# One instead of two tiles of nodes counted and summed by kind in a relational graph network, with VectorE's counting units ahead of its product copies

### Which function is being tuned?

```python
def _rgcn_layer(x, W, root, bias, src, dst, seg):          # seg = edge_type * N_NODES + dst
    agg = jax.ops.segment_sum(x[src], seg, num_segments=N_REL * N_NODES)
    agg = agg.reshape(N_REL, N_NODES, -1)
    return jnp.einsum('rnd,rde->ne', agg, W) + x @ root + bias

h = x
for l in range(N_LAYERS - 1):
    h = jax.nn.relu(_rgcn_layer(h, weights[l], roots[l], biases[l], src, dst, seg))
h = jax.nn.sigmoid(_rgcn_layer(h, weights[-1], roots[-1], biases[-1], src, dst, seg))
x = _layernorm(x + h)                                       # dst = min(6250 * u ** 2, 49999), sorted
```

### What was edited?

KT goes from 2 to 1: the second tile becomes a window in all three layers (its rows are gathered), there are 64 counting units instead of 128 and half of the dense blocks. No window of layer 0 has four units any more; the first 32 have two, and the other 16 have none. The x windows go from 16 to 8, with the products of x shared out among them as 16, six times 4, and 1. VectorE empties the root product right after the next h, and builds the first unit's one-hot matrices ahead of the product copies. ScalarE issues the last stores of h and of the products ahead of the last counts.

```diff
--- before.py
+++ after.py
@@ -46,7 +46,7 @@
 F16 = mybir.dt.float16
 BF16 = mybir.dt.bfloat16
 
-KT = 2
+KT = 1
 PAIR = 2
 UNITS = KT * P // PAIR
 BATCH = 2
@@ -60,7 +60,7 @@
 PACK = 10
 XNODES = 16
 XWINDOWS = KT * P // XNODES
-XPARTS = (8, 4, 4) + 12 * (2,) + (1,)
+XPARTS = (16,) + 6 * (4,) + (1,)
 
 
 def relational_graph_layers(nc, x, src, dst, edge_type, weights, roots, biases, out):
@@ -89,7 +89,8 @@
     PER_GROUP = GROUP // STAGE
     BLOCKS = T // BLOCK
     FAR_T = BLOCK - NEAR
-    MANY = (UNITS - BATCH * (T - KT)) // BATCH
+    MANY = max(0, UNITS // BATCH - (T - KT))
+    BUILT = KT + UNITS // BATCH - MANY
     ROW_X = T + 1
     PLANS = T + 1 + XWINDOWS + 1
     FIRST_X = T - sum(XPARTS)
@@ -101,8 +102,8 @@
         if l == 0:
             for j in range(KT):
                 made.append(("tile", j, j, j + 1))
-            made.append(("build", 2, KT, KT + MANY))
-            made.append(("build", 1, KT + MANY, T))
+            made += [run for run in (("build", 2, KT, KT + MANY), ("build", 1, KT + MANY, BUILT),
+                                     ("plain", None, BUILT, T)) if run[2] < run[3]]
             return made
         for g in range(GROUPS):
             made.append(("dense", g, s, s + BLOCKS))
@@ -392,7 +393,7 @@
 
         def stages_before(s):
 
-            n = s - KT
+            n = min(s, BUILT) - KT
             return max(0, 2 * n if n <= MANY else n + MANY)
 
         def walk(eng, l, item, done=None):
@@ -658,7 +659,7 @@
                             next_store(l, s - 3, tile_of(l, s, t, 3))
                     if kind == "build" and not isinstance(s, int):
                         flush(s - 2, g)
-                    elif kind == "build" and s - 2 >= KT:
+                    elif l == 0 and isinstance(s, int) and KT <= s - 2 < BUILT:
                         flush(s - 2, None)
                     if kind == "dense":
                         load_block(l, g, s, s0, 0)
@@ -674,15 +675,16 @@
 
             for l in range(L):
                 walk(act, l, item)
-                if l == 0:
-                    flush(T - 2, None)
-                    flush(T - 1, None)
                 if l < L - 1:
                     h_store(l, T - 2, TILE[l][T - 2])
                     next_store(l, T - 3, TILE[l][T - 3])
                     h_store(l, T - 1, TILE[l][T - 1])
                     next_store(l, T - 2, TILE[l][T - 2])
                     next_store(l, T - 1, TILE[l][T - 1])
+                if l == 0:
+                    for s in (T - 2, T - 1):
+                        if s < BUILT:
+                            flush(s, None)
             for s in range(T, T + 3):
                 last_steps(s, None)
             act.wait_ge(o_stored, 16 * T)
@@ -724,15 +726,16 @@
             V.tensor_scalar(xv["is_window"][:, :], part_no[:, :], float(XWINDOWS), None, ALU.is_lt)
             V.tensor_scalar(xv["is_last"][:, :], part_no[:, :], float(XWINDOWS - 1), None, ALU.is_ge)
             V.tensor_scalar(base[:, :], node_no[:, :], float(P), None, ALU.mult)
+            V.tensor_scalar(unit_key[:, :], node_no[:, 0:UNITS], float(PAIR * COUNT), None, ALU.mult)
 
             V.tensor_scalar(v["some"][:, :], part_no[:, :], float(KT + MANY), 2.0, ALU.is_lt, ALU.mult)
-            V.tensor_scalar(xv["some"][:, :], part_no[:, :], float(XPARTS.count(8)), 4.0, ALU.is_lt, ALU.mult)
-            V.tensor_scalar(xv["many"][:, :], part_no[:, :], float(XPARTS.count(8) + XPARTS.count(4)), 2.0, ALU.is_lt, ALU.mult)
-            link(V.tensor_scalar(xv["share"][:, :], part_no[:, :], float(XWINDOWS - XPARTS.count(1)), 1.0, ALU.is_lt, ALU.add))
+            link(V.tensor_scalar(xv["least"][:, :], part_no[:, :], 0.0, float(XPARTS[-1]), ALU.mult, ALU.add))
             V.tensor_scalar(v["least"][:, :], v["some"][:, :], 2.0, None, ALU.add)
-            link(V.tensor_tensor(xv["same"][:, :], xv["some"][:, :], xv["many"][:, :], ALU.add))
-            V.tensor_tensor(xv["least"][:, :], xv["same"][:, :], xv["share"][:, :], ALU.add)
-            V.tensor_scalar(unit_key[:, :], node_no[:, 0:UNITS], float(PAIR * COUNT), None, ALU.mult)
+            for w in range(XWINDOWS - 1):
+                if XPARTS[w] > XPARTS[w + 1]:
+                    link(V.tensor_scalar(xv["some"][:, :], part_no[:, :], float(w + 1), float(XPARTS[w] - XPARTS[w + 1]),
+                                         ALU.is_lt, ALU.mult))
+                    link(V.tensor_tensor(xv["least"][:, :], xv["least"][:, :], xv["some"][:, :], ALU.add))
             link(V.tensor_scalar(part_1[:, :], part_no[:, :], 1.0, None, ALU.add))
             V.tensor_scalar(shift[:, :], node_no[:, 0:P], part_1[:, 0:1], None, ALU.is_equal)
             V.scalar_tensor_tensor(v["is_window"][:, :], part_no[:, :], float(T), past[:, :], ALU.is_lt, ALU.mult)
@@ -906,13 +909,15 @@
                 first, end, chunk, twice = window(dve, t)
                 used = dve.snap(x_steps + steps * l + twice + (PAIRS - 1))
                 second = dve.snap(first + 2)
+                builders = units() if units else ()
+                parts = max(1, len(builders))
                 before()
                 quad(first, first, chunk, used, t, dst_t)
+                if builders:
+                    builders[0][0]()
                 after_first()
-                builders = units() if units else ()
-                parts = max(1, len(builders))
                 for i in range(parts):
-                    if builders:
+                    if builders and i:
                         builders[i][0]()
                     with dve.Fori(cut(dve, second, end, i, parts), cut(dve, second, end, i + 1, parts), 2) as g:
                         quad(g, first, chunk, used, t, dst_t)
@@ -937,10 +942,12 @@
                     dve.wait_ge(h_stored, n * 16)
                 V.tensor_scalar(h_sb[:, :], z_sb[:, :], 0.0, None, ALU.max).then_inc(h_ready, 1)
 
-            def empty_products(n):
+            def empty_root(n):
                 dve.wait_ge(r_stored, n * 16)
                 dve.wait_ge(r_ready, n + 1)
                 V.tensor_copy(rstage[:, :], ps_root[0]).then_inc(r_taken, 1)
+
+            def empty_products(n):
                 for half in range(2):
                     dve.wait_ge(y_stored[half], n * 16)
                     for k in range(half * HG, (half + 1) * HG):
@@ -1016,6 +1023,8 @@
                 def before():
                     if not isinstance(s, int) or s >= 1:
                         next_h(l, s - 1)
+                    if not isinstance(s, int) or s >= 2:
+                        empty_root((l + 1) * T + (s - 2))
 
                 def after_first():
                     after_products(l, s)
@@ -1072,7 +1081,9 @@
             for l in range(L - 1):
                 walk(dve, l, item, take_group)
                 next_h(l, T - 1)
+                empty_root((l + 1) * T + T - 2)
                 after_products(l, T)
+                empty_root((l + 1) * T + T - 1)
                 empty_products((l + 1) * T + T - 1)
             for half in range(2):
                 dve.wait_ge(y_stored[half], 16 * T * L)
```

### Where does the old version spend its time?

The page is one execution under the profiler, slowest core; times in us unless marked ns, Lnnn a source line. Parts: engine busy times, 40 slices in busy tenths (PEclk is TensorE's granted clock), DMA queues, the critical chain, the costliest instruction groups (busy, mean ns, idle before and its releaser), DMA issues.

```text
span 6163.6 us, 96948 instructions
## 1 busy us (share of the span) xinstructions
PE 5118.0 (83%) x16394; PEld 3020.7 (49%) x16395; DVE 2258.0 (37%) x5167; ACT 506.8 (8%) x1506; POOL 3923.8 (64%) x4072
## 2 busy tenths in 40 slices
PE   7999888888888888886789999998867788899665
PEld 4555444444444444443455555555544454455443
DVE  5111455554454444442233333334422222233333
ACT  2222100000000000000000000000000111111111
POOL 1554577665556555537777666667767777677676
PEclk9999988888888888888899999999988899999887
DMA  5554344444344444434566667755544556566343
GB/s 184 171 171 162 116 125 140 145 145 134 128 148 146 149 140 139 142 119 141 169 181 188 192 197 215 219 152 166 171 139 143 165 172 187 174 205 202 113 118 109
DMA packets 619556, 974.13 MB, mean 158 GB/s; under 512 B 198081, under 2 KB 443469, under 8 KB 619469
## 3 DMA queue, kind: packets, MB, share of 16 engines
q0 software_dynamic: 195072, 532.94, 29.8%
q10 hardware_dynamic: 410612, 428.87, 20.9%
q1 hardware_dynamic: 13785, 11.32, 0.6%
HBM read 728.76 MB, written 244.03 MB: 158 GB/s over the span
## 4 chain that ended last, share of the span: by engine, by line
PE 51%; POOL 20%; issue 14%; DMA 4%; DVEq 4%; DVE 4%; ACTq 3%; ACT 1%; POOLq 0%; SPq 0%
PE bank L1172 21%; POOL gath L483 20%; PE bank L1112 14%; PE bank L1271 8%; PE bank L1240 4%; DMA gath<-ytab,rowslot 3%; PE bank L1105 2%; DVE key_hot L979 2%; DVEq L373 1%; PE bank L1252 1%; DVEq L977 1%; ACTq L342 1%; ACTq L608 1%; DMA gath<-in_x,rowslot 1%; DVE low_hot L977 1%
## 5 line engine op out<-in xcount | busy, mean ns | idle before, releaser
L483 POOL DMA_INDIRECT gath<-ytab,rowslot x3744 | 3615.0, 966 | 1844.4 <-issue 1089.0
L1172 PE MATMUL bank<-gath,hot 128*128 x9328 | 2635.5, 434 | 599.0 <-SPq L461 507.9
L1172 PEld LDWEIGHTS bank<-gath,hot 128*128 128x128 f32 x9328 | 1906.7, 214 | 1307.3 <-issue 1022.2
L872 DVE SCALAR_TENSOR_TENSOR hot<-node_no,base,dst_t 128x256 f32<-128x256 f32 x2142 | 1022.1, 486 | 1992.8 <-PE bank L1172 1952.6
L1112 PE MATMUL bank<-w_sb,h_t 128*128 128x512 f32 x2352 | 1036.9, 594 | 0.0
L1271 PE MATMUL bank<-dense 128*128 128x512 f32 x1568 | 707.8, 606 | 33.0 <-DMA dense<-htab 33.0
L1112 PEld LDWEIGHTS bank<-w_sb,h_t 128*128 128x128 f32 x2352 | 449.3, 191 | 502.6 <-issue 481.6
L1240 PE MATMUL bank<-key_hot,low_hot 128*128 x1136 | 333.5, 402 | 328.0 <-DVE key_hot L979 315.9
L571 ACT COPY rowslot<-rows_t x936 | 181.1, 193 | 4589.4 <-PE bank L1172 3959.4
L483 POOL DMA_INDIRECT gath<-in_x,rowslot x320 | 306.0, 956 | 371.6 <-ACT rowslot L552 283.7
L1271 PEld LDWEIGHTS bank<-dense 128*128 128x128 f32 x1568 | 298.4, 194 | 396.9 <-issue 356.8
(11 more groups left out here) (208 smaller groups left out, 1057.7 us busy)
## 6 DMA issues: line engine op xcount, KB each, us to landing
ytab<-ystage ACTq DMA_DIRECT2D x294, 512.0 KB, 3.6
gath<-ytab,rowslot POOLq DMA_INDIRECT x3744
dense<-atab ACTq DMA_DIRECT2D x56, 1024.0 KB, 6.9
atab<-dense ACTq DMA_DIRECT2D x64, 784.0 KB
dense<-atab ACTq DMA_DIRECT2D x56, 768.0 KB
dense<-htab ACTq DMA_DIRECT2D x56, 512.0 KB, 8.3
dense<-htab ACTq DMA_DIRECT2D x56, 384.0 KB
rtab<-rstage ACTq DMA_DIRECT2D x147, 128.0 KB
```

The costliest lines, as they stand in the source:

```text
L483: pool.indirect_dma_start(out=gath[:, i, :], out_offset=None, in_=table, in_offset=bass.IndirectOffsetOnAxis(ap=rowslot[:, i:i + 1], axis= ...
L872: V.scalar_tensor_tensor(hot[:, 2 * j:2 * j + 2, :], node_no[:, :].unsqueeze(1).broadcast_to([P, 2, P]), base[:, ds(row, 1)], given[:, col ...
L1172: made = mm(acc[:, 0:D], lhsT=hot[:, i, :], rhs=gath_flat[:, ds(of[i], D)], start=False, stop=False)
```

### How long did it take before?

| | us |
|---|---|
| median of 3 executions | 6147.15 (6138.27 to 6148.37) |
| the profiled execution, its own time | 6165.71 |
| its span | 6163.6 |
| PE busy, of the span | 5118.0 (83%) |
| POOL (gathers) busy | 3923.8 (64%) |
| DVE busy | 2258.0 (37%) |
| ACT busy | 506.8 (8%) |

### Faster or slower?

Faster: a run takes 3.8% less time than it did.

The changed kernel takes 5911.99 us (median of 4 executions, 5909.09 to 5915.21) against 6146.74 us: 0.9621 of the time before, with a 95% interval of 0.9604 to 0.9638. That is 235 us or 3.8% less. The profiled execution has a span of 5913.1 us.

The account below looks back on a forecast made before the run. It took TensorE to bound the start, TensorE and its waits for counting units layer 0, and GpSimd's gathers layer 2. Terms -55 - 270 + 25 + 105 = -195 gave 5,950 us, range 5,840 to 6,070.

Parts of the forecast that it names:

- Layer 0, forecast -270: Layer 0: less counting and waiting give -310, but 1,344 gathers need 1,700 us and some windows stay with TensorE, so -270.
- about 310 us for the halved counting: Layer 0: fewer counting matmuls, waits for VectorE and opening and closing matmuls, less 55 us for added sums, give -310.
- its terms for the step to one tile: Layer 0: 130 of 333 us of counting matmuls, half of 316 us waits, about 50 opening and closing, less 55.
- the remaining half of the waits: Layer 0: some of the other half of 316 us goes, as the first unit's matrices come ahead of the product copies.
- The start, forecast -55: Start, bound by TensorE: 96 gathers fewer, at 0.28 us of TensorE for each of two matmul records, -55 us.
- Layer 1, forecast +25: Layer 1: loses half of 354 us of dense matmuls that kept gathers back; gathers now need 1,700 of 1,730 us, +25.
- layer 2, forecast +105: Layer 2: nothing to hide its added gathers behind, +122 us, less some 20 us of stalls behind dense blocks, +105.
- these 20 us: Layer 2: some 20 us of stalls behind dense blocks, taken off the 122 us for added gathers.
- That it could end slower: Whole kernel: layer 0 gives back only 100 us, layer 1 pays 122; +72, about 6,220 us; chance of slower 0.06.

### Why the prediction came out right, and where its sizes were off

The prediction forecast 5,950 us (5,840 to 6,070) for the change, and the kernel took 5,912 us instead of 6,147. Its sum had four terms.

**The main cause** of the measured gain is that layer 0 went from being held up by TensorE, which waited for VectorE at the start of each counting window, to the pace of GpSimd's gathers. It lost 341 us (2102.5 to 1761.0), more than the whole gain of 235 us; GpSimd's idle times of over 1 us between the gathers of layer 0 went from 474 to 27 us. Either half of the change takes most of this by itself, and the larger one is VectorE's new order: put alone into the kernel with two tiles it made layer 0 316 us shorter, against 216 us for the step to one tile with the old order. That order builds the first one-hot matrices of a window's counting, reads the plan words for them and empties the root product ahead of the copies of the products. The two together give 341 and not 532, since with both the gathers' floor stands in the way: with one tile 1,344 gathers at 1.25 us are 1,680 us. Once the order is right, the step to one tile costs time: with two tiles and the new order the kernel takes 5842.6 us, 69 us less than with the whole change (the step then gives 36 us in the start and 26 in layer 0, and costs 30 and 102 in layers 1 and 2).

**Layer 0, forecast -270, measured -341.** The prediction took about 310 us for the halved counting, with "some" for the order in it, then cut the sum to 270 for the gathers' floor. It counted well: two fifths of the matmul records went (1,136 to 696), and with the old order and one tile TensorE's wait for the counting operands was 167.1 us, half of 315.9. But its terms for the step to one tile (130 us of counting matmuls, 158 of waits, 50 of opening and closing matmuls, less 55 for added sums) make 283 us, and that step with the old order took 216 off layer 0. The mis-sized step that matters is the order: it was left with the rest of the 310, 27 us, and with one tile it took 126 off layer 0 (1886.8 to 1761.0). So two errors of opposite sign partly cancel. The prediction gave the order a part of the remaining half of the waits, by the product copies alone. In one late window of layer 0, 2.0 of the 4.02 us that TensorE waited were not copies but VectorE's queue reading the plan words for the units. The change also moves these reads, ahead of the next h; there they delay VectorE too (its idle time before that step grew from 89.5 to 207.6 us over most of layer 0), but TensorE's products of the window, 7.03 us, cover most of the delay. Reading them early, all else as before, took 125 us off the kernel with two tiles; the units ahead of the copies, with the root product emptied early, took 177 us more (6019.9 to 5842.6). Of these last two pieces the root product has little part by the trace, since the transposes that wait for its copy had no idle time ahead of them in layer 0 before; it was not tried alone.

**A wait costs more than its length.** With the order alone TensorE did the same 5,753 records in layer 0 with 180 us less idle time, and was also 136 us less busy, at a mean granted clock of 0.95 of 2.4 GHz instead of 0.87. In one window of before, 24 matmul records took 8.00 us behind a wait of 4.02 us, at a mean granted clock of 0.72, so partly at the lower level of 1.2 GHz, and the next 24, 12 us later, 6.06 us at 1.00. A single wait does not settle it: with only the plan words read early, 24 records took 6.10 us in one window after a wait of 1.93 us and 7.99 in the next after 1.91. The Trainium skill, "TensorE: Matmul & The Clock Gate", in "What's actually happening", says that a gate sets this clock between 1.2 and 2.4 GHz by how busy TensorE has been; the trace agrees, with 0.87 and 0.95 for the same work. The prediction priced the waits by their length alone, and this is the second reason why its term was too small.

**The start, forecast -55, measured -36.** TensorE had about the 192 records fewer that the prediction counted (752 to 559 with gathered rows), but they were 38 us of its busy time, 0.20 us each and not 0.28. And its waits for gathered rows grew from 29.3 to 49.5 us. The gathers are issued in rounds of 32, and so their number fell from 320 to 256, not by 96; the last of them ran at 1.25 us each behind the last product (598.7 us), the very last issued at 645.9 us, with the first gather of layer 0 at 647.1. That the start stays with TensorE was wrong for these last 47 us.

**Layer 1, forecast +25, measured +28, and layer 2, forecast +105, measured +99.** Both layers got 96 gathers more, 120 us at 1.25 us each. In layer 1 the second tile had held the gathers back, and giving this back pays most of the bill: the kernel before without that tile's dense matmuls had, in one execution, a layer 1 of 1660.3 us instead of 1732.1 (1720.0 to 1732.1 in three traces). Another 20 us or so are the tile's own step, in which no gather is named: GpSimd's idle times in layer 1 of over 1 us sum to 126 us before and to 26 after, and a single one of 22.7 us stands at the second tile. In layer 2 that tile's dense matmuls cost at most 5.5 us of 1646.0, and the missing step of the tile gives 19.6 us (its gap at 5714 us), so the layer pays 120 - 20. The prediction had these 20 us right in size, but put them to stalls behind the dense blocks and not to the tile's step, so that this term came out by luck.

**That the gathers set the layers after the change** was shown for layers 1 and 2 by leaving the new kernel's dense matmuls out, in one execution: TensorE had 196 us less work there, and the two layers were 23 us shorter. For layer 0 it is read from the trace: with 0.95 us of busy time for a gather and 0.30 us until the next, its 1,344 gathers are 1,680 of 1,761 us, with 27 us of longer breaks and 33 us from the last of them to the first of layer 1. The Trainium skill, "Perfetto Trace Analysis", in "DMA Instruction — SWDGE (GPSIMD)", says that such a span is the generating of the descriptors, not the movement of the data. The trace agrees in that a gather's data land later: 0.95 us busy, but 2.8 us from issue to landing.

**That it could end slower** was given 6 in 100, for the case that layer 0 gives back only 100 us. No run was like that: the step to one tile with the old order took 216 us off layer 0, and layer 1 grew by 28 us and not by 122.

### What carries over to other kernels?

When a wait is put down to an engine, look at what that engine did just before: a stretch of "issue" on it, and rows of its queue in the chain (here DVEq at the line that reads the plan), mean that it was reading registers or working on them, and such reads can be moved to where another engine's work covers them. When a change has two halves that aim at the same stage, work out each one alone against the stage's floor: here the new order, which costs nothing elsewhere, went from 2102.5 to 1786.5 us by itself, and the step to one tile then gained 26 us there and paid 96 gathers more in each of the two other layers. And where one engine issues everything at a fixed pace, count its instructions first: 96 gathers were 120 us in a layer without slack.

### What did the runs show of the hardware?

- Words read into registers take time on an engine's queue, though the engine shows as idle. VectorE's queue, in the kernel before (ns min/median/max):

```profile
L373 DVEq TENSOR_LOAD <-bplan x128: 297/309/1189, 713.3 to 2745.9; - x128
```

  Each read is 0.31 us (median), with about 0.2 us of register work behind it. A window with two units has three of them. The first runs beside VectorE's last copy; the other two, with the arithmetic, are 2.0 of the 2.80 us from that copy to the first one-hot matrix for the counting, and the other 0.8 are registers of the counting loop. The Trainium skill, "DMA: Bandwidth & Descriptors", in "Latency and other measured facts", gives about 600 ns as the floor of a tensor_load; here the shortest were 0.30 us, and the measurement decides.
- The granted clock moved by 0.08 in layer 0 (0.87 to 0.95) with the same work and 180 us less idle time, which came with another 136 us less of busy time. In layers 1 and 2, where the gathers set the time, a lower clock did not make them longer: without the dense matmuls it fell from 0.92 to 0.88 and from 0.83 to 0.78, and the layers were still 17 and 6 us shorter.
